# Loading the two halves of q and k from two DMA queues, in a four-layer attention kernel

### What does this kernel compute?

```python
x_norm = modulate(_ln(x), shift_a, scale_a)
q, k, v = split(x_norm @ W_qkv + b_qkv)                 # 16 heads of 8
attn_w = softmax(einsum('bhqd,bhkd->bhqk', q, k) * scale)
x = x + gate_a * (einsum('bhqk,bhkd->bhqd', attn_w, v) @ W_proj + b_proj)
q_c, (k_c, v_c) = _ln(x) @ W_qc + b_qc, split(_ln(context) @ W_kvc + b_kvc)
x = x + attention(q_c, k_c, v_c) @ W_cproj + b_cproj
x = x + gate_m * (gelu(modulate(_ln(x)) @ W_mlp1 + b_mlp1) @ W_mlp2 + b_mlp2)
```

### Which lines change?

The two loads of a unit are no longer issued by one loop on SP. A helper issues one set's load on the engine it is given, with the same two waits: for the unit's parts to be stored, and for the buffer to be free. SP issues set 0's load at the head of its step, as before. ScalarE issues set 1's in the same step, after its copy of the divided values OT and before the copy of the maxima. The semaphore, the count that TensorE waits for, and all bytes stay as they are.

```diff
+        def load(eng, u, s):
+
+            stored(eng, u, 1)
+
+            wait(eng, "st_psum", 4 * (u.n("att") - BUFS + 1))
+            rows = p_dram[u.buf].rearrange("c x (d s j) t -> s (x d) c (j t)", d=HD, s=SETS)
+            eng.dma_start(QKH[HALF * s:HALF * s + ROWS, u.buf, :, :, :].rearrange("r c j t -> r c (j t)"), rows[s])\
+               .then_inc(qk_in[u.apar], 16)
...
-            def loads(u):
-                a = u.n("att")
-                stored(sp, u, 1)
-
-                wait(sp, "st_psum", 4 * (a - BUFS + 1))
-                rows = p_dram[u.buf].rearrange("c x (d s j) t -> s (x d) c (j t)", d=HD, s=SETS)
-                for s in range(SETS):
-                    sp.dma_start(QKH[HALF * s:HALF * s + ROWS, u.buf, :, :, :].rearrange("r c j t -> r c (j t)"), rows[s])\
-                      .then_inc(qk_in[u.apar], 16)
...
             def step(s):
                 if attending(s.load):
-                    loads(s.load)
+                    load(sp, s.load, 0)
                 if attending(s.soon):
                     maxima(s.soon)
...
                 if old:
                     divided(s.old)
+                if attending(s.load):
+                    load(act, s.load, 1)
                 if split and s.split.turned:
                     first_part(s.split)
                 if soon:
```

### What did one profiled run look like?

The page is one execution under the profiler, slowest core; times in us unless marked ns, Lnnn a source line. Parts: engine busy times, 40 slices in busy tenths (PEclk is TensorE's granted clock), DMA queues, the critical chain, the costliest instruction groups (busy, mean ns, idle before and its releaser), DMA issues.

```text
span 947.1 us, 27145 instructions
## 1 busy us (share of the span) xinstructions
PE 797.3 (84%) x10716; PEld 589.5 (62%) x10716; DVE 561.8 (59%) x1424; ACT 531.1 (56%) x940; POOL 465.6 (49%) x761
## 2 busy tenths in 40 slices
PE   1565898998879888898878888879888999999987
PEld 1333666676757666676756666657675655566667
DVE  6754877653268866563378886564346676666521
ACT  0134767756647666566536565455652546577763
POOL 2543656435755554435755434333563344455554
PEclk9999989859989887779999997786998999999999
DMA  9288878820277768620277665662025646677202
GB/s 307 54 241 218 191 153 188 175 42 8 80 186 176 176 154 165 126 56 8 64 170 171 141 130 116 122 124 36 2 66 136 137 113 148 134 162 171 53 27 72
DMA packets 147202, 118.41 MB, mean 125 GB/s; under 512 B 39572, under 2 KB 133093, under 8 KB 146565
## 3 DMA queue, kind: packets, MB, share of 16 engines
q1 hardware_dynamic: 144939, 112.09, 52.8%
q10 hardware_dynamic: 2138, 4.59, 1.4%
HBM read 69.17 MB, written 46.42 MB: 122 GB/s over the span
## 4 chain that ended last, share of the span: by engine, by line
PE 50%; DMA 23%; ACT 8%; SPq 7%; DVE 5%; issue 4%; POOL 3%; POOLq 0%; ACTq 0%; DVEq 0%
DMA QKH<-MT 16%; PE SS L784 11%; PE O L784 10%; PE P L784 8%; PE SC L784 7%; DMA QKH<-parts 5%; PE QK L784 5%; ACT PR L442 3%; SPq L302 3%; PE P L929 3%; PE P L923 2%; PE XB L815 2%; SPq L310 2%; DMA parts<-PT 2%; DVE QKH L596 1%
## 5 line engine op out<-in xcount | busy, mean ns | idle before, releaser
L711 DVE TENSOR_REDUCE MX<-SC 128x8 f32<-128x1024 f32 (+1 forms) x256 | 258.1, 1008 | 189.3 <-PE SC L784 186.9
L442 ACT ACTIVATE PR<-SS 128x1024 f32<-128x1024 f32 (+1 forms) x224 | 228.0, 1018 | 135.6 <-PE SS L784 134.6
L784 PE MATMUL SS<-QKH 50*77 50x128 bf16 (+1 forms) x2048 | 114.8, 237 | 63.3 <-DMA QKH<-MT 54.0
L539 POOL TENSOR_SCALAR XN<-X,MV,RSTD 128x128 f32<-128x128 f32 x192 | 156.6, 824 | 10.3 <-PE XB L815 0.3
L784 PEld LDWEIGHTS SS<-QKH 50*77 50x77 bf16 (+1 forms) x2048 | 69.6, 112 | 131.1 <-issue 59.5
L557 POOL TENSOR_TENSOR X<-X,YT 128x256 f32<-128x256 f32 x96 | 69.7, 726 | 130.9 <-DVE YT L662 66.7
L784 PE MATMUL O<-PR,VXA 77*32 77x128 f32 (+1 forms) x3072 | 123.5, 299 | 3.3 <-ACT PR L442 2.6
L784 PE MATMUL SC<-QKH 48*128 48x77 bf16 (+1 forms) x2048 | 100.7, 225 | 18.4 <-DMA QKH<-parts 9.9
L391 ACT ACTIVATE XNT<-XB,LSH,LSC 128x128 f32<-128x128 f32 x192 | 76.7, 452 | 45.0 <-PE XB L815 44.9
L554 POOL TENSOR_TENSOR YT<-YT,GATE 128x256 f32<-128x256 f32 x56 | 40.6, 725 | 123.8 <-DVE YT L662 83.5
L784 PEld LDWEIGHTS O<-PR,VXA 77*32 77x32 f32 (+1 forms) x3072 | 84.7, 118 | 24.3 <-issue 15.2
(11 more groups left out here) (109 smaller groups left out, 1260.3 us busy)
## 6 DMA issues: line engine op xcount, KB each, us to landing
QKH<-parts SPq DMA_DIRECT2D x128, 384.0 KB, 6.1
parts<-PT SPq DMA_DIRECT2D x96, 192.0 KB, 3.0
parts<-PT SPq DMA_DIRECT2D x96, 128.0 KB, 4.0
GATE<-gate_rows SPq DMA_DIRECT2D x56, 128.0 KB, 3.6
parts<-PT SPq DMA_DIRECT2D x96, 64.0 KB, 2.7
W<-in_w SPq DMA_DIRECT2D x4, 1024.0 KB, 7.6
parts<-PT SPq DMA_DIRECT2D x32, 115.5 KB, 2.0
parts<-PT SPq DMA_DIRECT2D x32, 77.0 KB, 4.1
```

The source lines that it names most:

```text
L442: act.activation(dst, SS[0:u.T, :, :], ACT.Exp, **more).then_inc(S["p_ready"], 1)
L539: last = pool.tensor_scalar(XN[:, b, :], X[:, u.seq(b), :], MV[:, b, 0:1], RSTD[:, b:b + 1], ALU.subtract, ALU.mult)
L711: dve.tensor_reduce(dst, SC[:, :, 0:HG * u.T].rearrange("p s (j k) -> p s j k", j=HG), AX.X, ALU.max)\
L784: return pe.matmul(o, l, r, start=start, stop=stop, **more)
```

### How long did it take before?

| | |
|---|---|
| median of three runs | 946.17 us |
| the profiled execution's own time | 948.93 us |
| its span | 947.1 us |
| TensorE matmul busy | 797.3 us (84%) |
| VectorE busy | 561.8 us (59%) |
| ScalarE busy | 531.1 us (56%) |
| GpSimd busy | 465.6 us (49%) |
| SP's DMA queue, share of 16 engines' span | 52.8% |
| ScalarE's DMA queue | 1.4% |
| loads of q and k (QKH<-parts), issue to landing | 128 of 384 KB, median 6.1 us |
| share of the chain that ended last: DMA QKH<-MT | 16% |
| DMA QKH<-parts | 5% |
| TensorE, DMA and ScalarE | 50%, 23%, 8% |

### Faster or slower?

Faster: a run takes 4.2% less time than it did.

The changed kernel takes 905.73 us (median of four, 901.75 to 909.99) against 947.71 us of the kernel before in the same comparison: a ratio of 0.958, 95% interval 0.950 to 0.966. That is 42 us faster, where 8 were forecast. Here and in the experiments a ratio leaves out executions in a slower state of the chip and a median does not, so the two don't divide into each other exactly.

The account below looks back on a forecast made before the run. TensorE was taken as busiest, held at step heads in attention units by late row maxima. From 946 us, minus 19 for those waits, plus 6 for ScalarE's issue and 5 for its stored-parts wait, came 938 us, range 918 to 961.

Parts of the forecast that it names:

- The wait: TensorE's waits for row maxima at step heads in attention units: 0.6 us less on each of 32, 19 of 55.2 us.
- The first reason: SP's queue: without set 1's load SP reaches the maxima about half of 1.72 us earlier, not before ScalarE's copy of them.
- the second gave the rest: Second reason, in the ring: only one load ahead of the maxima; with the first reason about 0.6 us a step.
- the sum: Whole kernel: 946 - 19 (waits for maxima) + 6 (ScalarE's issue) + 5 (its wait for stored parts) = 938 us.
- The costs on ScalarE: On ScalarE: 0.1 us on 64 units for the issue, 6 us back; 5 us from its stored-parts wait reaching TensorE.
- the 20 assumed: ScalarE's wait for stored parts: about 20 of SP's 33.7 us stay; a quarter, 5 us, reaches TensorE.
- The strongest way to the other side: ScalarE's stall on stored parts holds exponentials and TensorE; most of 33.7 us added, about 962 us; slower by over 1%: 0.26.

### Why was the prediction wrong?

**The main cause.** In the two profiled executions 30.0 of the 44.2 us came in layer 2, and there the change did one thing: it took set 1's load out from behind SP's waits. SP, held by stores that need a copy from ScalarE, had issued both 384 KB loads 0.8 and 1.3 us after the copy of the maxima had ended, at the median, and the maxima right behind them. ScalarE issues its load 2.4 us sooner, so 92 of the loads' 192 packets had started when the maxima were issued, where it had been none: the maxima's last packet came 3.6 us after their issue and not 4.9, TensorE's waits for them in this layer fell from 18.9 to 8.3 us, and its granted clock (a share of 2.4 GHz) rose from 0.86 to 0.98, with 22.2 us less of busy time for the same matmuls. In the other layers the load left at most 0.1 us sooner than before. This is read from the traces; no run moved the load in layer 2 alone.

**What the second queue itself did not do.** It did not speed up the loads: from the first issue to the last landing a unit's two loads took 7.1 us before and 7.3 with the change. With both on ScalarE's queue it was 7.0, and TensorE's waits for transfers were 45.6 us, about the 47.3 of the change; that kernel took 934.37 us (ratio 0.995, 0.988 to 1.002), with more waits for the exponentials (26.2 us and not 11.4) and for VectorE's maxima (14.6 and not 10.4). With both loads on SP and one moved behind the maxima the kernel took 952.97 us (ratio 1.008): the wait for the maxima fell from 55.2 to 15.7 us, but that for the loads rose from 13.8 to 53.5. With the loads split but ScalarE's issued ahead of its first exponential it took 938.29 us (ratio 0.994, 0.984 to 1.005): 28.9 us of waits for transfers, and 44.0 for exponentials. So the load has to leave early, and from a place where its issue and its wait for the stored parts do not hold ScalarE. Only the change met both, with 905.73 us (ratio 0.958).

**The wait: its size nearly right, its reason only in part.** The prediction took 0.6 us off each of 32 waits for the maxima, 19 us in all, since SP would reach the maxima sooner and one load fewer would stand ahead of them. The waits fell by 15.9 us, from 55.2 to 39.3. The first reason gave 0.08 us a unit, since SP mostly stood waiting for the copy of the maxima; the second gave the rest, 0.6 us at the median from issue to last packet (4.7 to 4.1), most of it in layer 2. So the 0.6 is partly luck. The 5.8 us that came off the waits for the loads had no term.

**The step that failed: the sum had small waits only, and nothing for TensorE's busy time.** It left that time at what it was. In the profiled executions it fell from 797.3 to 768.8 us with the same 10716 matmuls, 28.5 of the 44.2 us between the two spans, and idle time gave 15.7, where the sum had 8 us net. The granted clock of layer 2 went from 0.86 to 0.98 and that of layer 1 from 0.87 to 0.94. The waits very likely stand behind a part of this. In the kernel before, with nothing changed but four extra matmuls a unit put ahead of the wait for the maxima in layers 1 and 2, TensorE was busy for 768.6 us apart from them and not 797.3, and the time at 1.2 GHz in these layers fell from 122.9 to 34.1 us. With the change it was 34.1 us too. In the two kernels that moved the waits or added to them it was 122.9 (one load behind the maxima) and 169.7 us (the maxima issued by ScalarE). That is one execution of each. The Trainium skill, TensorE: Matmul & The Clock Gate, "HAM oscillation — how this bites in real kernels", describes a loop in which each wait for a DMA sends the matmuls behind it to half rate. This case agrees in so far as the time at half rate in layers 1 and 2 fell when waits were shortened or filled; that each wait does it is not shown.

**What stays open: how much of the 42 us is the clock's.** The kernel with extra matmuls was faster by a ratio of 0.985, with an interval (0.964 to 1.005) that holds no change. Layer 0 of the changed kernel had a lower clock than before (0.84 against 0.89). In layer 1 most of the 17.7 us was busy time (13.9), but the kernel that had one load behind the maxima and gained nothing was busy there for only 176.0 us too (187.2 before, 173.3 with the change), so that part need not be the change's. And executions with the same mean clock still differ: at 0.917 the changed kernel took 906.62 us and the kernel before 947.15 and 947.21; at 0.943 they took 904.84 and 929.72. So 25 to 41 us of gain stand beside an equal clock. These executions of the kernel before come from other comparisons, and of all these only the changed kernel's at 904.84 us was profiled, so which waits gave those 25 to 41 us is not known; 28.5 us of busy time holds for one pair of executions.

**The costs on ScalarE: priced at 11 us, TensorE's waits for exponentials rose by 2.8.** Six microseconds were set for the issue and five for the wait for the stored parts. The issue took 0.31 us, and in 39 of 64 units it started 0.06 us after the copy of the divided values did, so that it lay under that copy, hidden. ScalarE waited 15.3 us for the parts, less than the 20 assumed, and SP's own wait fell from 33.7 to 19.0. TensorE's wait for exponentials went from 8.6 to 11.4 us, and that for VectorE's maxima from 8.5 to 10.4.

**The strongest way to the other side did not come here, but it is real.** It was that ScalarE's stall on the stored parts would hold the exponentials. With the load issued ahead of the first exponential it did: 44.0 us of waits for them. A place two instructions later made the difference.

**How much the load still costs.** With set 1's load cut from 384 KB to 8 KB the kernel before took 855.34 us (ratio 0.918): 8% less, of which the change got about half. The rest is bytes on shared engines: issued by ScalarE with no load in their queue, the maxima still took 5.0 and 4.9 us in layers 0 and 1, while the loads of SP were under way. The Trainium skill, DMA: Bandwidth & Descriptors, "Issuing engines are not separate DMA queues", says that DMAs of any issuing engine end up on the same 16 engines and that starting them from several engines saves only the sequencer's time. This case agrees, with these 5.0 and 4.9 us and with the 7.1 and 7.3 us that a unit's two loads took from one queue and from two. What ScalarE's issue saved in layer 2 was time in which SP's program was held by its waits, 2.4 us a unit.

### What carries over to other kernels?

When a small transfer with a deadline stands behind large ones, look at all deadlines of that queue before reordering it: in one queue the wait moved from the maxima to the loads, 55.2 and 13.8 us becoming 15.7 and 53.5, at no gain. A second engine's queue did not move the bytes faster here. It let a transfer leave 2.4 us sooner where the first engine's program was held, and it helped only where its engine could issue under work already running; ahead of an exponential the same issue cost all that it brought. So look, layer by layer, at what each issue waits for: one step is not enough, since the one shown here saved 1.3 us in the issue of the maxima and the average unit 0.08. And when short waits of TensorE are taken away, look at its busy time and granted clock too: in the two profiled executions the matmuls gave 28.5 us and the idle time 15.7. But compare several executions before crediting that to the change.

### What did the runs show of the hardware that was not expected?

- A queue of its own gave the 16 KB of maxima no way past the loads: 5.0 and 4.9 us to the last packet in the layers where loads were under way, and 2.2 us where they were issued ahead of the loads.
- Time from issue to landing depended on how far apart the two 384 KB loads of a unit were issued, more than on their queues: 6.1 us at the median with 0.4 us between them in one queue, 4.9 with 1.8 to 3.0 us between them in one queue, 5.2 and 5.5 in two queues. All 768 KB together took 7.1 us from one queue and 7.3 from two.
- Issues are far from equal: one 384 KB load on ScalarE's queue took 0.31 us, two on SP took 0.80 us in one step and 1.80 in another, two 8 KB transfers of maxima 1.28 us.
- TensorE with 128 more matmuls was busy no longer than before (796.7 us against 797.3, one execution of each).
- The time at the lower clock differs between executions where the work does not: ahead of layer 0 it was none in the kernel before and 50.8 us in the kernel with extra matmuls in layers 1 and 2.
